# Batch 1's key and value products from rounded halves, and experts ahead of the expert searches in two passes

## The edit

The key and value products of batch 1 (`rkv(1, 1)` and `rkv(2, 1)`) become `kv_split`: 12 matmuls each of rounded halves, in place of float32 ones. Their weights are rounded by ScalarE (`round_kv_weights`) and subtracted by GpSimd and VectorE, half each; their inputs are rounded by ScalarE (`round_mixed`) and subtracted by VectorE (`split_mixed`), into the buffers of `silu_hi` and `silu_lo`. In the first and third pass the last experts stand ahead of parts 6 to 8 of `combine_weights`, and ScalarE's copies and TensorE's `spread_comb` are in other places. GpSimd's subtractions of the shared inner products and of the key weights are in other places too. Only declarations of semaphores are left out of the diff.

```diff
@@ -221,6 +221,9 @@
         sig_cr = inner[:, 3:7, :].rearrange("p c s -> p (c s)").bitcast(f32).rearrange("p (t h) -> p t h", h=H)
         sig_key = inner[:, EC - 4:EC, :].rearrange("p c s -> p (c s)").bitcast(f32).rearrange("p (n s) -> p n s", s=S)
         rwkv = ww_rel
+
+        kv_w_hi, kv_w_lo = (w[:, 1].rearrange("p k s -> p (k s)") for w in (actT_hi, actT_lo))
+        kv_hi, kv_lo = ([w[:, KH * n:KH * (n + 1), :] for n in range(2)] for w in (silu_hi, silu_lo))
         inner_first = mixed[:].rearrange("p w k s -> p (w k s)").bitcast(bf16)[:, 0:EC * S].rearrange("p (c s) -> p c s", s=S)
         inner_of = [inner_first, inner]
 
@@ -414,6 +421,11 @@
                 g.tensor_tensor(kl[:, cols], key_stage[:, cols], kh[:, cols].bitcast(f32),
                                 ALU.subtract).then_inc(key_w_lo_ready, 1)
 
+            def split_kv_weights():
+                pool.wait_ge(kv_w_hi_ready, 1)
+                g.tensor_tensor(kv_w_lo[:, 0:S], kv_w[:, 0].rearrange("p k m -> p (k m)"), kv_w_hi[:, 0:S].bitcast(f32),
+                                ALU.subtract).then_inc(kv_w_lo_ready[0], 1)
+
             def split_value_weights(n):
                 pool.wait_ge(val_hi_ready, 1)
                 vh, vl = (w[:, :, :].rearrange("p m h -> p (m h)") for w in (val_hi, val_lo))
@@ -426,9 +438,9 @@
 
                 if s == 0:
                     if j == 0:
-                        pool.wait_ge(shared_down_lo_ready, 1)
+                        pool.wait_ge(pool_normed_ready, T)
                     if j == 1:
-                        pool.wait_ge(key_w_lo_ready, 1)
+                        pool.wait_ge(inner_rstd_ready, 1)
                     if j == 2:
                         pool.wait_ge(residual_scale_ready, 16)
                     if j == 3:
@@ -479,27 +491,28 @@
             load_gate_up(3)
             g.dma_start(expert_down[:, :, :], expert_down_d).then_inc(down_loaded, 16)
             inv_std(POOL_NORM)
+            split_shared(0, 0)
+            split_shared(0, 1)
             pool.wait_ge(shared_down_hi_ready, 1)
             g.tensor_tensor(shared_down_lo[:].rearrange("p s h -> p (s h)"), shared_down,
                             shared_down_hi[:].rearrange("p s h -> p (s h)").bitcast(f32),
                             ALU.subtract).then_inc(shared_down_lo_ready, 1)
-            split_shared(0, 0)
-            split_shared(0, 1)
             for h in range(2):
                 residual_scalars(POOL_NORM, h)
-            pool.wait_ge(inner_ready, 4)
+            pool.wait_ge(comb_ready, 1)
             split_key_weights(0)
-            split_shared(1, 0)
             pool.wait_ge(comb_ready, 2)
             split_key_weights(1)
             inv_std(2)
             pool.wait_ge(mixed_ready, 3 * KH)
+            split_shared(1, 0)
             split_shared(1, 1)
             split_value_weights(0)
             split_value_weights(1)
             r_over_b(0)
             pool.wait_ge(rwkv_ready, KH)
             split_key_weights(2)
+            split_kv_weights()
             inv_std(3)
             pool.wait_ge(key_in_lo_ready, KH)
             split_key_weights(3)
@@ -516,6 +529,7 @@
             add_x1(1)
             add_channel_mix(1)
             inv_std(7)
+            pool.wait_ge(actT_lo_ready, KH * 3 + 1)
             split_shared(2, 0)
             split_shared(2, 1)
             pool.wait_ge(comb_ready, 4)
@@ -644,11 +658,23 @@
                 else:
                     a(shared_main_hi[j % 2], sig_f[:, s, :], ACT.Copy).then_inc(shared_inner_hi_ready, 1)
 
-            def r_sigmoid(b):
+            def round_kv_weights():
+
+                act.wait_ge(kv_loaded, 16)
+                a(kv_w_hi, kv_w[:].rearrange("p w k m -> p (w k m)"), ACT.Copy).then_inc(kv_w_hi_ready, 1)
+
+            def round_mixed(w):
+
+                act.wait_ge(val_step, 2)
+                for k in range(KH):
+                    act.wait_ge(mixed_ready, 3 * KH + KH * w + (KH if w == 2 else k + 1))
+                    a(kv_hi[w - 1][:, k, :], mixed[:, w, k, :], ACT.Copy).then_inc(kv_hi_ready, 1)
+
+            def r_sigmoid(b, chunks=range(KH)):
                 n = STEP["r", b, 0]
                 if b:
                     act.wait_ge(gain_ready, KH * b)
-                for k in range(KH):
+                for k in chunks:
                     filled(n, k)
                     a(sig_r[:, k, :], ring_bank(n, k)[:, :], ACT.Sigmoid).then_inc(act_read_ring, 1)
 
@@ -719,18 +745,17 @@
             shared(0, 1)
             expert(0, 5)
             expert(0, 6)
+            copy_hi(1, 0)
             round_shared(0, 1)
-            copy_hi(1, 0)
-            expert(0, 7)
             copy_hi(1, 1)
-            expert(0, 8)
+            experts(0, 7, 9)
             copy_bf(1, 0)
             expert(0, 9)
-            copy_comb(0)
             copy_bf(1, 1)
             round_key_weights(0)
             shared(1, 0)
             expert(0, 10)
+            copy_comb(0)
             round_shared(1, 0)
             round_key_weights(1)
             exp_logits(1)
@@ -754,7 +779,9 @@
             keep_inner_norm(2)
             load_exp_table(0)
             k_exp(0)
-            experts(1, 8, EC)
+            experts(1, 8, 10)
+            round_kv_weights()
+            expert(1, 10)
             half_residual(1)
             copy_hT(1, G2, B2)
             round_key_in(0)
@@ -763,7 +790,10 @@
             key(0, 1)
             copy_hT(2, G1, B1)
             keep_inner_norm(4)
-            r_sigmoid(1)
+            round_mixed(1)
+            r_sigmoid(1, [0])
+            round_mixed(2)
+            r_sigmoid(1, [1])
             load_exp_table(1)
             k_exp(1)
             key(0, 2)
@@ -794,14 +824,12 @@
             copy_hi(3, 0)
             expert(2, 6)
             copy_hi(3, 1)
-            expert(2, 7)
+            experts(2, 7, EC)
             copy_bf(3, 0)
-            expert(2, 8)
             copy_bf(3, 1)
-            experts(2, 9, EC)
-            half_residual(2, [0, 1])
             copy_comb(2)
             shared(3, 0)
+            half_residual(2, [0, 1])
             round_shared(3, 0)
             half_residual(2, [2, 3])
             exp_logits(3)
@@ -968,6 +996,19 @@
                 for k in range(KH):
                     dve.wait_ge(delta_ready, KH * 2 * b + k + 1)
                     mix_into(mixed[:, w, k, :], (MIX_R, MIX_K, MIX_V)[w], k).then_inc(mixed_ready, 1)
+
+            def split_v_weights():
+
+                dve.wait_ge(kv_w_hi_ready, 1)
+                v.tensor_tensor(kv_w_lo[:, S:2 * S], kv_w[:, 1].rearrange("p k m -> p (k m)"), kv_w_hi[:, S:2 * S].bitcast(f32),
+                                ALU.subtract).then_inc(kv_w_lo_ready[1], 1)
+
+            def split_mixed(w):
+
+                for k in range(KH):
+                    dve.wait_ge(kv_hi_ready, KH * (w - 1) + k + 1)
+                    v.tensor_tensor(kv_lo[w - 1][:, k, :], mixed[:, w, k, :], kv_hi[w - 1][:, k, :].bitcast(f32),
+                                    ALU.subtract).then_inc(kv_lo_ready, 1)
 
             def key_part(b):
 
@@ -1102,17 +1143,13 @@
             expert(0, 4)
             combine_weights(0, 0, 6)
             shared(0, 1)
-            expert(0, 5)
-            combine_weights(0, 6, 8)
-            expert(0, 6)
-            split_actT(1, [0])
-            expert(0, 7)
-            combine_weights(0, 8, PARTS)
-            split_actT(1, [1])
-            experts(0, 8, 10)
-            times_comb(0, 0, 4)
+            experts(0, 5, 7)
+            split_actT(1)
+            experts(0, 7, 10)
+            combine_weights(0, 6, PARTS)
             shared(1, 0)
             expert(0, 10)
+            times_comb(0, 0, 4)
             shift_logits(1)
             times_comb(0, 4, 8)
             shared(1, 1)
@@ -1157,6 +1194,7 @@
             finish_ffn(1, 1, stats=False)
             ffn_stats(1, 0)
             ffn_stats(1, 1)
+            split_v_weights()
             key_silu(0, 0)
             norm(4, X1)
             inner_offset(4)
@@ -1165,6 +1203,8 @@
             mix(1, 0)
             mix(1, 1)
             mix(1, 2)
+            split_mixed(1)
+            split_mixed(2)
             key_part(1)
             wkv_part(1)
             rwkv_part(1)
@@ -1208,10 +1248,9 @@
             split_actT(3, [0])
             expert(2, 7)
             split_actT(3, [1])
-            expert(2, 8)
-            combine_weights(2, 6, 8)
-            experts(2, 9, EC)
-            combine_weights(2, 8, PARTS)
+            experts(2, 8, 10)
+            combine_weights(2, 6, PARTS)
+            expert(2, 10)
             times_comb(2, 0, 4)
             shared(3, 0)
             times_comb(2, 4, 8)
@@ -1348,6 +1387,7 @@
                     pe.wait_ge(y_ready, 2 * B)
                 if j == 0:
                     pe.wait_ge(shared_down_lo_ready, 1)
+                    pe.wait_ge(comb_all_ready, 1)
                 pe.wait_ge(shared_inner_lo_ready, 2 * j + 2)
                 b = j % 2
```

(33 more changed lines are left out.)

## The computation

```python
x = x + 0.5 * ffn(layernorm(x))
x = x + rwkv_block(layernorm(x))
x = x + 0.5 * ffn(layernorm(x))

def ffn(x):                       # 8 experts of width 176, two per token
    shared_out = sigmoid(x @ shared_gate.T) * (x @ shared_up.T) @ shared_down.T
    weights = softmax(x @ router_w.T)
    top_w, top_idx = top_k(weights, 2)
    comb = scatter(top_w, top_idx)
    he = sigmoid(bf16(x) @ w_gate) * (bf16(x) @ w_up)     # every expert
    return x + shared_out + sum_e(comb[e] * (he[e] @ w_down[e]))

def rwkv_block(x):
    h = layer_norm(x, g1, b1); hh = time_shift(h)
    k = (h * tm_mk + hh * (1 - tm_mk)) @ Wk.T
    v = (h * tm_mv + hh * (1 - tm_mv)) @ Wv.T
    r = (h * tm_mr + hh * (1 - tm_mr)) @ Wr.T
    x = x + sigmoid(r) * wkv(k, v) @ Wo.T                 # wkv: one step, exp and a quotient
    h = layer_norm(x, g2, b2); hh = time_shift(h)
    kk = (h * cm_mk + hh * (1 - cm_mk)) @ Wkey.T
    sr = sigmoid((h * cm_mr + hh * (1 - cm_mr)) @ Wcr.T)
    return x + sr * (silu(kk) @ Wval.T)
```

## Where the time went without the edit

| | before |
|---|---|
| median of 3 runs | 197.37 us (197.22 to 371.43) |
| the profiled execution | 197.36 us |
| its span in the profile | 195.5 us |
| TensorE (PE) busy | 183.4 us, 94% |
| VectorE (DVE) busy | 151.9 us, 78% |
| ScalarE (ACT) busy | 113.2 us, 58% |
| GpSimd (POOL) busy | 69.7 us, 36% |
| PE share of the chain that ended last | 72% |
| VectorE share of that chain | 8% |

### Its profile

The page is one execution under the profiler, slowest core; times in us unless marked ns, Lnnn a source line. Parts: engine busy times, 40 slices in busy tenths (PEclk is TensorE's granted clock), DMA queues, the critical chain, the costliest instruction groups (busy, mean ns, idle before and its releaser), DMA issues.

```text
span 195.5 us, 3061 instructions
## 1 busy us (share of the span) xinstructions
PE 183.4 (94%) x1014; PEld 128.9 (66%) x1014; DVE 151.9 (78%) x367; ACT 113.2 (58%) x199; POOL 69.7 (36%) x100
## 2 busy tenths in 40 slices
PE   7689969989898999999999999999999998999994
PEld 2345538944343898898448798898987436874393
DVE  2898887988959989899347999476867996878943
ACT  3268868757597263467547262537874786667500
POOL 3778964251066310600554500455005810041000
PEclk9999999999999999999999999999999999999999
DMA  5999940000000000000000000000000000011003
GB/s 154 290 251 224 407 179 3 2 0 3 0 0 2 2 3 0 0 0 0 0 3 0 0 0 3 2 0 2 3 0 0 0 0 3 0 43 66 0 3 107
DMA packets 4351, 8.59 MB, mean 44 GB/s; under 512 B 496, under 2 KB 2672, under 8 KB 4080
## 3 DMA queue, kind: packets, MB, share of 16 engines
q1 hardware_dynamic: 3328, 6.16, 8.3%
q0 software_dynamic: 720, 2.16, 5.8%
q10 hardware_dynamic: 288, 0.08, 0.2%
HBM read 9.51 MB, written 1.05 MB: 54 GB/s over the span
## 4 chain that ended last, share of the span: by engine, by line
PE 72%; DVE 8%; issue 4%; ACT 2%; DVEq 0%
PE bank L1314 18%; PE bank L1387 11%; PE bank L1372 10%; PE bank L1444 9%; PE bank L1327 8%; PE bank L1358 5%; PE bank L1410 4%; PE bank L1398 4%; PE bank L1281 2%; DVE inner L919 2%; DVE mixed L919 2%; ACT sig_bf L623 1%; ACT hT L567 1%; DVE delta L960 1%; DVE e_inv L963 1%
## 5 line engine op out<-in xcount | busy, mean ns | idle before, releaser
L1327 PE MATMUL bank<-actT_bf,expert_gu 128*128 128x512 bf16 x176 | 42.4, 380 | 2.1 <-DVE inner L919 0.9
L623 ACT ACTIVATE sig_bf<-bank 128x512 bf16<-128x512 f32 x44 | 26.0, 597 | 16.2 <-PE bank L1327 14.2
L1327 PEld LDWEIGHTS bank<-actT_bf,expert_gu 128*128 128x128 bf16 x176 | 15.7, 97 | 24.7 <-DVE inner L919 3.9
L372 POOL TENSOR_TENSOR rstd<-var_eps,minus_half 128x2 f32<-128x2 f32 x16 | 12.0, 748 | 20.3 <-DVE var_eps L843 17.2
L1444 PE MATMUL bank<-val_hi,silu_hi 128*128 128x256 f32 x64 | 18.5, 289 | 0.1
L1444 PE MATMUL bank<-val_hi,silu_lo 128*128 128x256 f32 x64 | 18.1, 283 | 0.0
L1444 PE MATMUL bank<-val_lo,silu_hi 128*128 128x256 f32 x64 | 18.1, 283 | 0.0
L919 DVE TENSOR_TENSOR inner<-sig_bf,bank 128x512 bf16<-128x512 bf16 x22 | 14.8, 682 | 2.3 <-ACT sig_bf L623 2.3
L919 DVE TENSOR_TENSOR mixed<-sig_bf,bank 128x512 bf16<-128x512 bf16 x22 | 14.7, 681 | 1.3 <-ACT sig_bf L623 1.2
L1038 DVE TENSOR_TENSOR inner<-inner,bank 128x512 f32<-128x512 f32 x16 | 10.4, 683 | 6.8 <-ACT inner L689 6.7
L826 DVE BATCH_NORM_STATS2 stats<-X 128x6 f32<-128x256 f32 x32 | 12.0, 416 | 3.1 <-DMA X<-in_x 2.9
(11 more groups left out here) (130 smaller groups left out, 439.5 us busy)
## 6 DMA issues: line engine op xcount, KB each, us to landing
expert_gu<-in_expert_gu POOLq DMA_DIRECT2D x3, 384.0 KB, 5.3
X<-in_key SPq DMA_DIRECT2D x1, 1024.0 KB, 5.9
val_stage<-in_val SPq DMA_DIRECT2D x1, 1024.0 KB, 8.1
result<-X SPq DMA_DIRECT2D x3, 256.0 KB, 2.2
expert_down<-in_expert_down POOLq DMA_DIRECT2D x1, 704.0 KB, 8.1
X<-in_x SPq DMA_DIRECT2D x2, 256.0 KB, 3.5
X<-in_x SPq DMA_DIRECT2D x1, 512.0 KB, 9.5
kv_w<-in_rkv SPq DMA_DIRECT2D x1, 512.0 KB, 4.8
```

The lines of the kernel that those rows point to most:

```text
L372: g.tensor_tensor(rstd[:, q, 0, tiles], var_eps[:, q, 0, tiles], minus_half[:, tiles], ALU.pow).then_inc(rstd_ready, 1)
L623: a(sig_bf[:, n % 2, :], ring_bank(n, 0)[:, :], ACT.Sigmoid).then_inc(act_read_ring, 1)
L1327: last = mm(ring_bank(n, side)[:, :], expert_gu[:, c, side, k, :], actT_bf[:, j % 2, k, :], start=(k == 0), stop=(k == KH - 1))
```

## A guess before measuring

TensorE, busy 94% of the span, was taken to bound the kernel through its work and idle gaps. Savings of 1.55 + 0.7 + 0.7 = 2.95 us took 197.37 to about 194.4 us, range 192.9 to 196.4.

## Timing with the edit

Change in run time: -1.4%.

The changed kernel takes 194.5 us (median of 4 runs, 194.26 to 194.74) against 197.32 us for the kernel before: a ratio of 0.986, 95% interval 0.9843 to 0.9877. That is 2.8 us, or 1.4%, faster. One run of the kernel before took 371.43 us and is no part of the ratio.

A forecast was written before the change was run, and what follows sets the result against it.

The forecast's parts named there:

- all three sources named: Whole kernel: batch 1's split products 1.55 us, first pass 0.7 us, third pass 0.7 us.
- one term: Batch 1's key and value products: TensorE gives up 2 x 0.78 = 1.55 us.
- the two others: First pass and third pass: shorter TensorE waits, 0.7 us gained in each.
- Batch 1, mis-sized: Batch 1's two changed products: 3.5 us each in float32, 2.74 us as rounded halves, 1.55 us saved.
- Helpers off the path: Batch 1: ScalarE copies and VectorE subtractions, about 0.65 us each, and weight splits should stay off the path.
- First pass: Next shared product starts about 1.0 us earlier with comb write after experts; VectorE's later scaling leaves 0.7 us.
- GpSimd's new places: Third pass: splits leave the normalization but may slow the comb write, covered by the 1.6 us shared product.
- its way to slower: VectorE sets first pass and batch 1's key part, comb 1 us late, GpSimd's later splits delay batch 0: 198.5 us.
- Third pass: right: Third pass: search parts 6 and 7 go behind the multiplication that frees the bank; 0.7 us of TensorE's wait goes.
- the slower comb write: Third pass: GpSimd's splits may slow the comb write, which the 1.6 us shared product covers.

## Afterwards

### Why the prediction was right, and where its terms were off

194.4 us was predicted and 194.5 us measured, and all three sources named were real. Part of the closeness is luck: one term was 0.3 us too large, the two others together 0.26 us too small, a loss of 0.10 us was not foreseen, and a condition worth 1.2 us was met by the change without being priced.

- **Main cause.** The 2.8 us come from three places, and TensorE was the engine that worked or waited in each. Batch 1's key and value products take 5.60 us of TensorE from rounded halves instead of 6.87 us in float32; with float32 put back the kernel lost 1.2 us. The first pass gives 0.82 us: TensorE no longer waits 0.69 us for VectorE's comb write, which had taken 1.43 us beside a GpSimd subtraction and takes 0.69 us now, nor 0.81 us for the multiplication behind it; with the old order of that pass alone the kernel lost 0.9 us. The third pass gives 0.84 us: parts 6 and 7 of the search for the top two experts stand behind the multiplication that frees the bank; with that order undone the kernel lost 0.7 us, and TensorE's 0.81 us wait was back.
- **Batch 1, mis-sized.** The prediction took 3.5 us per float32 product, a third of a chain piece of three, and 2.74 us per split one, hence 1.55 us (2 x 0.78 is 1.56). The first of the three float32 products takes 3.70 us by the chain, so the two that change cost 3.44 us each; the split ones cost 2.80 us each. The term measures 1.24 us by the starts, and putting float32 back cost 1.2 us. Float32 costs 3.44 / 4 = 0.86 us a matmul here and a rounded half 2.80 / 12 = 0.23 us, so three products of halves cost about 0.8 of one in float32. The Trainium skill, "FP8 and Floating Point Precision", section "TensorE Precision Notes", has true float32 take four passes through the array; the trace's 3.7 times per matmul comes near it.
- **Helpers off the path: right.** The four copies, four subtractions and the weight splits make VectorE 3.1 us and ScalarE 3.3 us busier over the span than in the kernel without them. With them removed the lead ahead of batch 1's products stayed the same to 0.03 us, and VectorE still waits 0.21 us for the key product after its subtractions.
- **First pass: right in size, partly by the wrong reason.** The prediction had the product start 1.0 us earlier (1.08 measured) and 0.3 us given back by VectorE's later scaling (0.25 by the starts of the shared products, 1.08 down to 0.83). It took the order as the cause, and of TensorE's two waits it read only the second, not the 0.69 us for the comb write. But with the old order kept and GpSimd, in its new places, also held back until the write was done, the kernel took 194.57 us, no different from the changed one: it is enough to take GpSimd out of the write's way. No run holds GpSimd back in the kernel before with nothing else changed.
- **GpSimd's new places: the missed step.** The prediction named them for the third pass, and as later splits in its way to slower, and counted nothing for them. With all of GpSimd's subtractions where they were and the rest changed, the kernel took 195.72 us, a loss of 1.3 us; two of them alone (a quarter of the key weights and the second pass's first shared inner product) cost 1.2 us. In the new order they meet VectorE's scaling by comb, which then takes 2.21 and 1.44 us instead of 1.23 and 0.95. From the first shared product to batch 0's r product it takes 36.82 us with old order and old places, 36.86 with the old order and the new places, 37.22 with the new order and the old places, and 36.00 with both new: neither half of the change gains anything in the first pass without the other.
- **Third pass: right.** 0.7 us predicted, 0.84 us measured. GpSimd's wait there is worth 0.12 us with the new order, and the slower comb write that the prediction allowed for did not come (0.69 us).
- **A small loss that was not foreseen.** 0.10 us goes between batch 0's r product and its output projection (13.69 us before, 13.79 after). GpSimd's second-pass subtraction now stands there. It was back in its old place in the two kernels that had 13.69 us again, which fits, but no run isolates it.

### What to carry to other kernels

When GpSimd and VectorE both read SBUF, treat the pair as one resource: place a long GpSimd subtraction beside VectorE work that reads a PSUM bank or where VectorE is idle, and check those places again after each reorder of VectorE, since a good reorder can walk into them. If a VectorE instruction takes twice its usual time, look first at what GpSimd ran at its start, and then whether anything waits for that instruction: some collisions cost the full delay and some nothing. A single wait on GpSimd may be worth as much as a new order. And price the products that change from a chain piece that holds them alone (6.87 us for the pair), not from the average over a piece that begins with another.

### What the runs showed of the hardware

A VectorE `tensor_tensor` with both inputs in SBUF stands still while a GpSimd subtraction that began first runs, and then still takes nearly its whole own time. The comb write ended 0.55 us after GpSimd in two kernels (1.43 and 1.47 us long) and took 0.68 us with GpSimd idle. The stretched scalings ended 1.08 us (1.23 us long undisturbed) and 0.81 us (0.95) behind GpSimd, so each ends 0.13 to 0.15 us short of its own length behind it. The profile shows the whole as busy time of VectorE. It holds the other way too: a GpSimd subtraction that started behind a scaling took 2.15 us, where the same shape takes 1.28 us elsewhere. VectorE's multiplications with one input in a PSUM bank kept their 0.67 to 0.69 us beside the same subtractions. The Trainium skill, "SBUF — State Buffer", section "Who interferes with whom", says that a VectorE instruction with two SBUF inputs contends with a GpSimd one that reads SBUF, that one with at most one SBUF input does not as long as it is outside the 2-port modes, and that whoever issues first keeps the shared ports for the whole instruction. The comb write, the scalings and the multiplications agree with it.

One SBUF input is not always safe, though: VectorE's normalization, a `tensor_scalar` on one SBUF tensor, took 0.77 us beside a GpSimd subtraction and 0.41 us without one. In which mode it ran no run shows.

How far a collision carries depends on who waits. Two subtractions of 1.27 us each, neither of them urgent, moved the end of the kernel by 1.2 us, because the down products and the next pass's comb stood behind the stretched scalings. In the kernel with the old order and GpSimd held back, two scalings of 1.23 us took 2.02 and 1.70 us, nothing waited for them, and the time was the changed kernel's.
